# Turning quantised activations by DMA instead of on TensorE

### Which function is being tuned?

```python
x = x + tanh(g_xattn[0]) * xattn(ctx, ctx, layernorm(x))     # sim = ctx @ q^T / 16, softmax over axis 1
# feed-forward, H = 1024, I = 2752:
def fake_quant_linear(x, w_q, in_scale, w_scale):
    x_q = clip(x / in_scale, -448, 448)
    x_dq = x_q.astype(float8_e4m3fn).astype(float32) * in_scale
    return einsum('bsh,ih->bsi', x_dq, w_q * w_scale)
z = layernorm(x)
hidden = silu(fake_quant_linear(z, gate_w, ...)) * fake_quant_linear(z, up_w, ...)
x = x + tanh(g_ffn[0]) * fake_quant_linear(hidden, down_w, ...)
```

### What does the change do?

For rows 1 to 7 the sync engine issues one DMA transpose for each activation tile, from `qrow` straight to `qT`, each with a semaphore of its own. TensorE's transposes, ScalarE's evictions and their waits go for those rows; row 0 keeps them. The products of TensorE, and VectorE before it overwrites a buffer of `qrow`, wait for the transfers instead. The first transpose of a row waits until the last up product has read `qT`. The sync program's loop is written out for the rows.

```diff
--- before.py
+++ after.py
@@ -130,7 +130,8 @@
         s_z = sem("z_ready")
         s_q = sem("q_ready")
         s_qx = sem("q_transposed")
-        s_qe = sem("qT_written")
+        s_qe = sem("first_qT_written")
+        s_qt = [sem(f"q{j}_transposed_by_dma") for j in range(2 * TT)]
 
         s_gate = sem("gate_done")
         s_up = sem("up_done")
@@ -188,14 +189,27 @@
                 sp.dma_start(out[b, t * P:(t + 1) * P, h * 512:(h + 1) * 512], xs[odd][:, t, h * 512:(h + 1) * 512])\
                     .then_inc(s_store[t], 16)
 
+            def transpose_q(a, j):
+
+                w, t = divmod(j, TT)
+                sp.wait_ge(s_q, NJ * a + j + 1)
+                if j == 0:
+                    sp.wait_ge(s_up, PAIRS * a)
+                sp.dma_start_transpose(qT[:, w, :, t * P:(t + 1) * P], qrow[:, j % 2, :]).then_inc(s_qt[j], 16)
+
             def row(b, odd, following):
                 if following:
                     sp.wait_ge(s_score, TT * b + 2 * TT)
                     load_ctxt(b + 2)
                     sp.wait_ge(s_att, NG * b + 2 * NG)
                     load_ctx(b + 2)
+                transpose_q(b + 1, 0)
+                transpose_q(b + 1, 1)
                 for t in range(TT):
                     store(b, t, odd)
+                    if t == 0:
+                        transpose_q(b + 1, 2)
+                        transpose_q(b + 1, 3)
                     if following and t == 0:
                         sp.wait_ge(s_q, NJ * b + 2 * NJ)
                         load_xt(b + 2)
@@ -215,9 +229,8 @@
             load_ctxt(1)
             sp.wait_ge(s_att, NG)
             load_ctx(1)
-            with sp.Fori(0, BATCH - 3, 2) as b:
-                row(b, 0, True)
-                row(b + 1, 1, True)
+            for b in range(BATCH - 2):
+                row(b, b % 2, True)
             row(BATCH - 2, 0, False)
             for g in range(NG):
                 store_half(BATCH - 1, g, 1)
@@ -333,10 +346,6 @@
                 if following:
                     make_z(a, 2, 1 - odd)
                     make_z(a, 3, 1 - odd)
-                    q_evac(a, 0)
-                    q_evac(a, 1)
-                    q_evac(a, 2)
-                    q_evac(a, 3)
 
             row(0, 0, True)
             with act.Fori(1, BATCH - 2, 2) as b:
@@ -351,8 +360,10 @@
             def transpose_means(a):
 
                 pe.wait_ge(s_copied, TT * a + TT)
-                if not first(a):
-                    pe.wait_ge(s_qe, NJ * a)
+                if isinstance(a, int) and a == 1:
+                    pe.wait_ge(s_qe, NJ)
+                elif not first(a):
+                    pe.wait_ge(s_x1, NG * a)
                 for t in range(TT):
                     m = pe.transpose(ps_misc[1][:, t * P:(t + 1) * P], means[:, t, :], ident[:, :])
                 m.then_inc(s_mean, 1)
@@ -398,8 +409,11 @@
                 m.then_inc(s_qx, 1)
 
             def product(b, p, w):
-                if p == 0:
-                    pe.wait_ge(s_qe, NJ * b + TT * (w + 1))
+                if p == 0 and first(b):
+                    pe.wait_ge(s_qe, TT * (w + 1))
+                elif p == 0:
+                    for t in range(TT):
+                        pe.wait_ge(s_qt[TT * w + t], 16 * b)
                 if w == 0:
                     pe.wait_ge(s_wgu[p], 32)
                     if p >= 2 or not first(b):
@@ -475,15 +489,8 @@
                 down(b, 1, 0, KI // 2)
                 down(b, 0, KI - 4, KI)
                 down(b, 1, KI // 2, KI)
-                if following:
-                    q_transposes(a, 0)
-                    q_transposes(a, 1)
                 down(b, 2, 0, KI)
-                if following:
-                    q_transposes(a, 2)
                 down(b, 3, 0, KI)
-                if following:
-                    q_transposes(a, 3)
 
             row(0, True)
             with pe.Fori(1, BATCH - 1) as b:
@@ -661,8 +668,10 @@
                     out=v, in0=zmag_slot(a, j), scalar=1.5 * MIN_NORMAL * ROUND, in1=v, op0=ALU.max, op1=ALU.add))
 
             def row_subtract(a, j):
-                if j >= 2:
-                    dve.wait_ge(s_qx, NJ * a + j - 1)
+                if j >= 2 and first(a):
+                    dve.wait_ge(s_qx, j - 1)
+                elif j >= 2:
+                    dve.wait_ge(s_qt[j - 2], 16 * a)
                 need(row_at["sum", j])
                 row_at["rounded", j] = mark(dve.scalar_tensor_tensor(
                     out=qrow[:, j % 2, :], in0=zmag_slot(a, j), scalar=1.5 * MIN_NORMAL * ROUND, in1=z_slot(a, j),
```

### What does the profiler show before the change?

How to read it: one execution, slowest core, us unless ns; L and a number is a source line. 1 busy time by engine, 2 the same in 40 slices (tenths; PEclk the granted TensorE clock), 3 DMA queues, 4 the chain that set the end, 5 groups by cost and what they waited for, 6 DMA issues and landing times.

```text
span 629.7 us, 11308 instructions
## 1 busy us (share of the span) xinstructions
PE 607.2 (96%) x4478; PEld 444.2 (71%) x4478; DVE 482.2 (77%) x1045; ACT 197.9 (31%) x241; POOL 37.9 (6%) x67
## 2 busy tenths in 40 slices
PE   4999995999999999999999999999999999999997
PEld 4688874478674877568684786658775686848863
DVE  4297789457897868968699678978689687995771
ACT  0073324222144233332244222441343322442210
POOL 7032000000000100000000000001000000000000
PEclk9899999899999999999999999999999999999999
DMA  8999999040302222050220412031120500000001
GB/s 250 280 288 237 232 240 220 36 168 21 114 1 97 104 67 67 0 184 16 67 67 33 167 56 77 0 133 67 67 67 0 200 0 0 0 33 35 2 1 68
DMA packets 16023, 59.17 MB, mean 94 GB/s; under 512 B 3648, under 2 KB 3648, under 8 KB 14720
## 3 DMA queue, kind: packets, MB, share of 16 engines
q1 hardware_dynamic: 10672, 41.95, 18.3%
q0 software_dynamic: 5328, 16.91, 13.5%
HBM read 67.38 MB, written 8.39 MB: 120 GB/s over the span
## 4 chain that ended last, share of the span: by engine, by line
PE 93%; DVE 2%; DMA 2%; another core or an unknown queue 1%; ACT 0%; issue 0%; SPq 0%; POOL 0%
PE ps_down L432 25%; PE ps_up L410 23%; PE ps_gate L410 23%; PE ps_misc L368 9%; PE ps_misc L385 8%; PE ps_misc L396 2%; DMA ctxT<-ctx_t 2%; PE ps_gate L415 1%; DVE stats L528 0%; DVE x_row L586 0%; PE ps_down L375 0%; PE ps_misc L357 0%; ACT w_down L288 0%; DVE w_down L660 0%
## 5 line engine op out<-in xcount | busy, mean ns | idle before, releaser
L432 PE MATMUL ps_down<-w_down,hq 128*128 128x512 bf16 x704 | 158.8, 383 | 8.1 <-DMA w_down<-down_tail 7.8
L410 PE MATMUL ps_up<-qT,w_up 128*128 128x256 bf16 x1344 | 161.0, 273 | 1.1 <-ACT qT L296 1.1
L410 PE MATMUL ps_gate<-qT,w_gate 128*128 128x256 bf16 x1344 | 161.1, 273 | 0.0
L410 PEld LDWEIGHTS ps_up<-qT,w_up 128*128 128x128 bf16 x1344 | 130.8, 98 | 22.5 <-issue 5.6
L410 PEld LDWEIGHTS ps_gate<-qT,w_gate 128*128 128x128 bf16 x1344 | 131.1, 98 | 19.0 <-issue 4.2
L432 PEld LDWEIGHTS ps_down<-w_down,hq 128*128 128x128 bf16 x704 | 68.0, 99 | 90.3 <-DMA w_down<-down_tail 8.3
L305 ACT ACTIVATE act_sb<-ps_gate,fac 128x512 f32<-128x512 f32 x80 | 54.7, 685 | 206.3 <-DVE hq L647 148.9
L606 DVE SCALAR_TENSOR_TENSOR act_sb<-ps_up,fac,act_sb 128x512 f32<-128x512 f32 x80 | 59.9, 749 | 34.3 <-PE ps_up L410 28.6
L368 PE MATMUL ps_misc<-ctxT,xT 128*128 128x256 f32 x256 | 59.3, 391 | 4.3 <-DMA ctxT<-ctx_t 4.2
L632 DVE SCALAR_TENSOR_TENSOR act_sb<-hmag,act_sb 128x512 f32<-128x512 bf16 x88 | 60.5, 687 | 1.1
L642 DVE SCALAR_TENSOR_TENSOR hq<-hmag,act_sb 128x512 bf16<-128x512 bf16 x88 | 59.9, 681 | 0.0
(11 more groups left out here) (66 smaller groups left out, 395.5 us busy)
## 6 DMA issues: line engine op xcount, KB each, us to landing
x_row<-x SPq DMA_DIRECT2D x16, 512.0 KB, 5.2
xT<-x_t SPq DMA_DIRECT2D x8, 1024.0 KB, 4.8
ctxT<-ctx_t SPq DMA_DIRECT2D x16, 512.0 KB, 4.8
ctx_sb<-ctx SPq DMA_DIRECT2D x8, 1024.0 KB, 4.9
out<-x_row SPq DMA_DIRECT2D x14, 512.0 KB, 2.7
w_gate<-gate_main POOLq DMA_DIRECT2D x10, 512.0 KB, 32.2
w_up<-up_main POOLq DMA_DIRECT2D x10, 512.0 KB, 34.5
w_down<-down_main POOLq DMA_DIRECT2D x1, 2816.0 KB, 46.3
```

What stands on the lines that cost most here:

```text
L410: m = pe.matmul(bank[p % 2][:, i * SEQ:(i + 1) * SEQ], wt[:, p, k, i * P:(i + 1) * P], qT[:, w, k, :], start=(k == 0), stop=(k == KD - 1))
L432: m = pe.matmul(ps_down[g % 2][:, :], hq[:, k, t * P:(t + 1) * P], w_down[:, k, h * 512:(h + 1) * 512], start=(k == 0), stop=(k == KI - 1))
```

### What were the times without the change?

| | before |
|---|---|
| time, median of 3 runs | 631.51 us (631.0 to 631.93) |
| the profiled execution: span | 629.7 us |
| TensorE busy in the span | 607.2 us (96%) |
| VectorE busy | 482.2 us (77%) |
| ScalarE busy | 197.9 us (31%) |
| TensorE busy between 349 and 424 us, one steady row | 75.0 of 75.0 us, granted clock 1.00 |
| VectorE busy in the same 75 us | 60.6 us |
| gate products, L410 | 1344 matmuls, 161.1 us, so 1.9 us for sixteen |
| TensorE transposes, L396, x256 | 219 ns median, overlapping each other |
| ScalarE evictions to `qT`, L296, x32 | 31.7 us, 1015 ns each |

### Did it help?

The kernel now needs 0.57% more time.

The changed kernel takes 635.19 us (median; 634.15 to 635.9 over 4 runs) against 631.39 us in the same job: a ratio of 1.0057, with a 95% interval of 1.0042 to 1.0071. It is slower by 3.8 us, or 0.6%.

A forecast was written before the change was run, and what follows sets the result against it. TensorE was taken as the bound: removing transposes saves 13.4 us, 631.5 to 618 us if nothing waits, but 5 us transfers in series make rows end 20 us later in all than before; predicted 650 us, range 617 to 735 us.

The forecast's parts named there:

- TensorE is busy through the row: In a steady row TensorE bounds the kernel, so only TensorE time or a new wait of TensorE moves the end.
- The transposes cost TensorE 1.9 us a row: 32 transposes leave TensorE each row: 1.9 us, 13.4 us in seven rows; 631.5 becomes 618 us if nothing waits.
- A transfer of 5 us, in series: Likeliest case at the row's end: tile 3 lands at 428.4 us, holding the up product, 2.9 us a row later.
- The 20 us of this term: Total delay against before from 5 us transfers in series, at 2.9 us a row.
- The estimate of over twice the store: Transposing transfer put at 5 us, over twice the plain 256 KB store's 2.1 us.
- Two smaller readings: Next row's up product 1.9 us after its gate product begins; tiles clipped at about 408.4, 412.4, 417.9 and 419.5 us.
- The way to the other side: Transfers landing within about 3 us of issue leave no wait before the up product: 618 us; chance of faster 0.37.

### Why was the prediction wrong?

The kernel was forecast at 650 us, slower because TensorE would wait for the transposing transfers. It took 635.2 us against 631.4 us: slower, but for another reason, so the direction was right by luck.

**The main cause.** The new transfers make a load behind them late. The sync engine issues the last transpose of a row, then 1 MB of `xT`, then the `x` whose statistics VectorE computes at the start of the next row. From VectorE's last clip, which makes the last activation tile, to its first statistics on that `x` it was 6.6 us before and 9.3 us after. Behind the statistics VectorE multiplies the first gate and up blocks (the hidden product), which frees the banks that TensorE needs for its third gate block. There was 2.4 us of slack there, and TensorE came 0.9 us earlier, so in five of the rows TensorE now waits 1.0 to 1.45 us for VectorE. With the transfers and the waits for them left out the kernel took 624.7 us, 10.5 us less, and TensorE had no such wait. With the transfers kept and only `x` issued ahead of `xT` it took 625.9 us. The same reordering in the kernel before gave 631.3 us against 631.2 us, so the order alone is worth nothing where the load was not late.

**TensorE is busy through the row, so only its time or a new wait counts.** This held. But a row that is 100% busy showed nothing of how near VectorE and the loads were to holding it; the slack of 2.4 us stood in the timeline, between the end of the first hidden product and the third gate block, and was not used.

**The transposes cost TensorE 1.9 us a row, 13.4 us in all, and all of that is won if nothing waits.** The size was right, the rest of the step was not. 1.03 us of it stood ahead of the third group of `down`, where VectorE had yet to free a bank by its first residual; with the transposes gone 0.87 us became a wait and 0.16 us was not won either. That is about 6 us of the 13.4 us in the six rows with that wait. With TensorE's transposes gone and no transfers in their place the kernel won only 6.3 us (624.7 against 631.0 us).

**The sum.** 13.4 us won; about 6 us of it lost at the residual wait; about 6.0 us of waits for the hidden product with some 0.17 us behind each; about 0.7 us between the third gate block and the last up block in each of five rows, which was read in one row and is put down to VectorE being late without a run of its own. 631.4 - 13.4 + 6.2 + 6.9 + 3.5 is 634.6 us, against 635.2 us measured.

**A transfer of 5 us, in series, so that tile 3 lands at 428.4 us and the up product waits.** This is the step that failed. The 28 transfers took 3.1 us each to landing (median; 3.0 to 5.2 us), against 2.0 us for a plain store of the same 256 KB. They overlap: in one row tile 2 was issued at 344.82 us and tile 3 at 346.42 us. Tile 3 so landed at 349.5 us, 1.9 us before the up product began at 351.38 us, and neither TensorE nor VectorE waited for a transfer in any row. The 20 us of this term were not there. The estimate of over twice the store had no row behind it. Two smaller readings were also off, without weight for the outcome: the gate product takes 1.75 us start to start and not 1.9 us, and the clips of tiles 1 and 2, which begin at 411.94 and 417.46 us, stand in the timeline but not among the rows named for them. What the forecast left at nothing was the other cost of a transfer, to the loads behind it: that is the main cause above, and leaving the transfers out gave back 10.5 us. The Trainium skill, VectorE: DVE Perf Modes, section "The three transpose paths", gives 1309 ns for a 128 x 128 tile through the DMA; taken eight times that would be an estimate of 10.5 us for the transfer here, and the trace shows 3.1 us for all eight blocks; the measured time is the one to use.

**The way to the other side: if a transfer lands within about 3 us, 618 us.** The condition was met and the time was not. This was the same omission: only the transfers' own users were looked at, not the loads issued behind them nor the wait that the transposes had covered. With both mended (`xT` last, the first residual earlier) the kernel took 621.0 us against 631.0 us, so 10.0 of the 13.4 us could be had.

### What carries over to other kernels?

Before a transfer is put into a queue, list what is issued behind it in that program and for each the slack of its first reader; the new transfer's own reader is often not the one that suffers. When work is taken off the busiest engine, look at what the instruction behind it waits for: work that filled a wait is not won by being removed. And when one of two waits is on a loop over other engines, taking away the other wins nothing: with VectorE's first residual moved earlier and nothing else changed, the kernel took 639.7 us against 635.2 us.

### What did the runs show of the hardware?

Issuing a transposing transfer of 128 x 1024 bf16 took the sync engine 1.23 to 1.34 us, where most plain ones took it 0.33 to 0.38 us; of the two issued right behind a transpose, the first took 0.58 us and the second 0.44 us. The DMA packets of its queue are 40240 in the kernel after, against 10672 before: 29568 more for 28 transfers of 256 KB. The line of the sync engine's transposes, and that of its queue (packets, MB, share of 16 engines) after and before:

```profile
L198 SPq DMA_TRANSPOSE qT<-qrow x28: 1231/1236/1341, 107.0 to 568.8; - x28
```

```profile
q1 hardware_dynamic: 40240, 49.30, 25.1%
...
q1 hardware_dynamic: 10672, 41.95, 18.3%
```

The Trainium skill, Advanced Engine Details and Errata, section "X-Bar Transpose (TRN2)", says that "TRN2 transpose DMAs are as fast as regular DMAs". Here they took 3.1 us against 2.0 us to landing at 256 KB, and over three times the issue time, so the measured numbers decide. The two are not quite alike: the transpose ends in SBUF, the plain store in device memory.

TensorE's granted clock fell to half after two short waits. With VectorE's first residual moved earlier, and nothing else changed from the changed kernel, it stood at 0.50 of 2.4 GHz (1.2 GHz, the lower of its two levels) over most of the gate block behind a wait of 2.41 us, and at 0.50 to 0.54 over the one behind a wait of 2.10 us. The two blocks cost about 3.2 us together. In the same run the blocks behind waits of 2.29, 2.33 and 2.46 us took the usual 1.9 us; the granted clock over the block behind 2.46 us was 1.00. What tells the two kinds apart was not tried.
